# A decoder kernel on eight cores: the multiply of the differential heads by their rms moves from VectorE to GpSimd, and the order of the steps is laid out anew

## The chip, the cores and the metric

The kernel runs on the 8 cores of one Trainium2 chip. Each core works on 2 of the 16 batches and exchanges nothing with the others. The metric is the device time in microseconds (us) of the slowest core. In this text PE is TensorE, DVE VectorE, ACT ScalarE, POOL GpSimd and SP SyncE, which issues the transfers.

## What is computed

A decoder layer in fp32 on x (16, 256, 512) and a context of the same shape: differential self-attention, cross-attention and a feed-forward network (FFN) with ternary weights, each followed by an addition of its input and a layer norm. The part that the change touches, cut from the reference:

```python
q = (x @ Wq.T).reshape(B, T, H, 2, hd)      # H = 16, hd = 16
p1 = softmax(einsum('bthd,bshd->bhts', q1, k1) * scaling)
p2 = softmax(einsum('bthd,bshd->bhts', q2, k2) * scaling)
attn = einsum(p1, v) - lambda_full * einsum(p2, v)
rms = jax.lax.rsqrt(jnp.mean(attn * attn, axis=-1, keepdims=True) + EPS)
attn = attn * rms * subln_weight
attn = attn * (1.0 - LAMBDA_INIT)
return attn.reshape(B, T, H * 2 * hd) @ Wo.T
```

The cross-attention multiplies its weights (256 by 256, with biases) from the side of the 256 rows, so its 16 heads have 16 channels each and its softmax runs over 512 columns; the FFN rounds W_up, W_gate and W_down (2048 wide) to -1, 0 or 1 times the mean of their magnitudes, and computes (silu(x W_up) * (x W_gate)) W_down.

## The kernel before, in words

All work of a core is cut into steps, tuples of a kind, the batch b (0 or 1) and indices. A table TIMES gives each step a time on a scale of turns, a table LAG adds an offset for each kind on each engine, and the order of an engine is its steps sorted by the sum (timed_steps, ORDER). Nothing else sets the order: each engine goes through its own list, and semaphores (class Signal) make a step wait for what it needs. A step that stands too early in a list holds up all behind it on its engine. The banks of PSUM are handed out in the order of PE's list, so a product also waits until the last user of its bank has been read; while the turns run, all products but S share one bank, ps_f.

The attention stages run in turns, 16 for each batch in stage 1 (self-attention, 32 softmax maps for the two halves) and 32 in stage 2 (cross-attention, 16 heads); stage 1 of batch 0 comes first, then stage 1 of batch 1, stage 2 of batch 0 and stage 2 of batch 1, with projections and norms among the turns. A turn's steps are these:

- A: products of queries and keys on PE (L701 in stage 1, L706 in stage 2), of which DVE takes the row maxima (L1165, L1168). T: PE transposes the maxima (L714), DVE splits them (L1175, L1177), and SP writes them as a row into the operands (L592, mrow).
- S: the scores less their maxima on PE (L725, L730), in two halves. ACT takes the exponential (L945, area_prob), POOL subtracts the high part from the fp32 value to get the low half (SUB, L1011).
- AV: PE multiplies both halves by the values (L761, 16 weight tiles), ACT copies the result out (AVE, L957, sums).
- After every fourth turn of stage 1 DVE closes 4 heads (a quarter, q = 0 to 3, of both token blocks): R1 reciprocal and product (L1186, L1187), R1M the products by reciprocal and lambda (L1193, L1198), R1B squares, their sum and the mean (L1204 to L1206, tile msq). POOL raises msq to -0.5 (its own R1B step, L1020, tile rrms). R1N on DVE multiplies the heads by rrms (L1211); the heads lie in area_act as attn. When two quarters are done, ATP on PE transposes them (L779), ACT and DVE split the result (act_h, act_l) and the output projection follows. In stage 2, OTP does the same with heads that R2 on DVE closes (L1222, L1226).

Around them: W splits a weight into fp16 halves, the high on ACT (L848), the low on DVE (L1139; W 0 to 4 are the first products' weights, W_X and W_O those of the cross-attention and the output). QKP, VVP, K2P, V2P and Q2P are projections of three matmuls to each pair of tiles (L613: high by high, low by high, high by low); QK and QKL split their results (L897, L1082), VVL is L1088. XSL and CSL split the inputs (L1077, L1079). WD loads a piece of an FFN weight into area_act (SP, L556 and near), WA sums its magnitudes on ACT (L863), WR and WQ round and sign it (L874, L881); of the four stages of area_act the first are in the places where W_X and W_O lay. UGP, UG and UL are the FFN's up and gate half (L803), DN the down half, LN1S, LN2S, LN1N and LN2N the norms, whose rstd is a power on POOL (L1024, L1029).

## Time and profile before

| | us |
|---|---|
| median of 2 runs | 433.55 (433.32 to 433.78) |
| the profiled execution | 433.33 |
| its span, slowest core (4) | 431.4 |
| the spans of the 8 cores | 423.0 to 431.4 |
| PE busy in core 4 | 333.5, 77% |
| DVE busy | 292.1, 68% |
| ACT busy | 248.3, 58% |
| POOL busy | 221.5, 51% |

The profile is of one execution and of its slowest core. The span runs from the first to the last instruction of that core; the execution's own time is 1.9 us longer. A row of a timeline reads: start, duration, engine, line and operation, output <- inputs, the shape, xcount where several are put together, and in square brackets how long the engine had been idle and what released it. Matmuls overlap one another, so a matmul's duration is more than the distance to the next.

### The profile page before, as it was taken

What the parts mean: (1) busy time and instruction counts of PE and PEld (TensorE: products, weight loads), DVE (VectorE), ACT (ScalarE), POOL (GpSimd) and SP (SyncE); (2) the same over time, 40 slices, a digit from 0 to 9 for tenths busy, and PEclk for the clock granted to TensorE, in tenths of its full rate; (3) what the DMA queues carried; (4) which work ended last, traced back from release to release, by engine and by line L of the source; (5) the groups of instructions that cost most, each with busy time, mean ns of one, the idle gap of its engine ahead of it and who ended that gap; (6) DMA issues with size and microseconds to landing.
All of it is one profiled execution on the core that took longest, in us unless ns stands there. A gap on an engine that the chain in (4) does not pass through costs nothing.

```text
span 431.4 us, 8268 instructions; the slowest of 8 cores (423.0 to 431.4 us)
## 1 busy us (share of the span) xinstructions
PE 333.5 (77%) x3232; PEld 206.6 (48%) x3232; DVE 292.1 (68%) x518; ACT 248.3 (58%) x441; POOL 221.5 (51%) x134
## 2 busy tenths in 40 slices
PE   0693787976877657759699768488999889989994
PEld 0561465744444332424254434235666656468841
DVE  0568946597777889797676875767688750656642
ACT  1545368775963651574589799648885464024410
POOL 9500625766481872377476789729555569110000
PEclk9996678999999988577799899879999999999998
DMA  6879365857843704423023835811000000000001
GB/s 167 283 178 204 107 239 154 217 190 121 255 143 115 150 6 60 85 76 100 8 94 81 189 99 135 184 51 51 2 2 2 2 2 2 26 27 2 0 2 49
DMA packets 18424, 41.60 MB, mean 96 GB/s; under 512 B 3409, under 2 KB 9554, under 8 KB 18002
## 3 DMA queue, kind: packets, MB, share of 16 engines
q1 hardware_dynamic: 17808, 41.03, 36.0%
q8 instruction: 26, 0.43, 0.4%
q10 hardware_dynamic: 578, 0.04, 0.1%
q14 instruction: 12, 0.10, 0.1%
HBM read 33.59 MB, written 1.05 MB: 80 GB/s over the span
## 4 chain that ended last, share of the span: by engine, by line
PE 43%; DVE 23%; ACT 10%; issue 10%; DMA 9%; POOL 3%; SPq 2%; POOLq 0%; ACTq 0%; DVEq 0%
PE ps_f L613 9%; PE ps_f L803 5%; DVE mcol L1168 4%; PE ps_s L613 4%; ACT area_prob L945 4%; PE ps_v L761 3%; PE ps_a L803 3%; DMA area_ops<-qk_l 3%; PE ps_a L706 3%; PE ps_s L730 3%; PE ps_s L803 2%; DMA area_ops<-mrow 2%; DVE mcol L1165 2%; DMA hid<-in_xT 2%; POOL area_prob L1011 2%
## 5 line engine op out<-in xcount | busy, mean ns | idle before, releaser
L1011 POOL TENSOR_TENSOR area_prob<-area_prob 128x1024 f16<-128x1024 f32 x96 | 185.0, 1940 | 83.1 <-ACT area_prob L945 81.7
L945 ACT ACTIVATE area_prob<-ps_s 128x512 f32<-128x512 f32 x192 | 110.0, 622 | 21.6 <-PE ps_s L730 11.4
L1168 DVE TENSOR_REDUCE mcol<-ps_a 128x1 f32<-128x512 f32 x128 | 82.8, 683 | 19.3 <-PE ps_a L706 18.4
L761 PEld LDWEIGHTS ps_v<-values,area_prob 128*128 128x128 bf16 (+1 forms) x1536 | 56.0, 99 | 28.0 <-ACT sums L957 9.5
L761 PE MATMUL ps_v<-values,area_prob 128*128 128x33 f16 (+1 forms) x1536 | 58.9, 186 | 8.5 <-ACT sums L957 5.9
L706 PE MATMUL ps_a<-area_ops 126*128 126x512 f16 x128 | 52.6, 434 | 11.4 <-DVE mcol L1168 8.0
L730 PE MATMUL ps_s<-area_ops 128*128 128x512 f16 x128 | 49.3, 407 | 12.5 <-ACT area_prob L945 10.3
L1165 DVE TENSOR_REDUCE mcol<-ps_a 128x2 f32<-128x512 f32 x64 | 41.3, 684 | 12.1 <-PE ps_a L701 11.8
L957 ACT ACTIVATE sums<-ps_v 128x260 f32<-128x260 f32 (+1 forms) x48 | 19.7, 411 | 25.1 <-PE ps_v L761 24.9
L1020 POOL TENSOR_TENSOR rrms<-msq,small 128x8 f32<-128x8 f32 x8 | 13.5, 1692 | 37.5 <-DVE msq L1206 37.5
L803 PE MATMUL ps_f<-fx_l,w 128*128 128x256 f16 x144 | 32.4, 272 | 0.0
L803 PE MATMUL ps_f<-fx_h,w 128*128 128x256 f16 x144 | 32.4, 272 | 0.0
L725 PE MATMUL ps_s<-area_ops 128*128 128x256 f16 x128 | 23.7, 291 | 8.6 <-DMA area_ops<-mrow 6.1
L701 PE MATMUL ps_a<-area_ops 126*128 126x256 f16 x128 | 25.4, 300 | 6.2 <-DVE mcol L1165 4.5
L874 ACT ACTIVATE area_act<-area_act,small 128x1024 f32<-128x1024 f32 x24 | 28.5, 1187 | 0.4 <-DVE small L1152 0.4
L881 ACT ACTIVATE w<-area_act,round_col 128x1024 fp8e4<-128x1024 f32 x24 | 28.6, 1192 | 0.0
L1029 POOL TENSOR_TENSOR rstd<-var,small 128x1 f32<-128x1 f32 x4 | 2.2, 540 | 49.1 <-DVE var L1056 49.1
L863 ACT ACTIVATE area_act<-area_act 128x1024 f32<-128x1024 f32 x24 | 25.9, 1080 | 2.0 <-DMA area_act<-in_w_ffn 2.0
L706 PEld LDWEIGHTS ps_a<-area_ops 126*128 126x128 f16 x128 | 12.9, 102 | 26.2 <-DVE mcol L1168 16.5
L730 PEld LDWEIGHTS ps_s<-area_ops 128*128 128x128 f16 x128 | 11.9, 100 | 22.3 <-ACT area_prob L945 16.7
L1024 POOL TENSOR_TENSOR rstd<-var,small 128x1 f32<-128x1 f32 x8 | 4.4, 545 | 30.4 <-DVE var L1056 30.4
L613 PE MATMUL ps_s<-fx_h,wa_h 128*128 128x256 f16 x24 | 7.5, 313 | 14.5 <-DVE wa_l L1139 14.5
(205 smaller groups left out, 673.1 us busy)
## 6 DMA issues: line engine op xcount, KB each, us to landing
area_act<-in_w_ffn SPq DMA_DIRECT2D x48, 512.0 KB, 4.4
area_ops<-qk_h SPq DMA_DIRECT2D x32, 128.0 KB, 4.9
area_prob<-in_wa SPq DMA_DIRECT2D x4, 512.0 KB, 12.0
area_ops<-qk_l SPq DMA_DIRECT2D x16, 128.0 KB, 5.4
hid<-in_xT SPq DMA_DIRECT2D x2, 512.0 KB, 6.5
area_prob<-in_wa SPq DMA_DIRECT2D x1, 1024.0 KB, 14.7
hid<-in_ctx_in SPq DMA_DIRECT2D x2, 512.0 KB, 9.2
area_act<-in_wx SPq DMA_DIRECT2D x1, 1024.0 KB, 13.6
```

What stands on the lines that cost most here:

```text
L613: last = pe.matmul(dst, a, c, start=k == 0 and j == 0, stop=k == n - 1 and j == 2)
L706: last = pe.matmul(bank_a(s), q_op[0:ROWS_A, i * P:(i + 1) * P], k_op[0:ROWS_A, h * D:(h + 1) * D], start=True, stop=True)
L730: last = pe.matmul(bank(s), k_op[0:ROWS_B, h * D + kb * P:h * D + kb * P + P], q_op[0:ROWS_B, h * D:(h + 1) * D], start=True, stop=True)
L761: last = pe.matmul(ps_v[:, r * width:(r + 1) * width], part[:, col:col + P], rhs, start=start, stop=True, skip_group_check=True)
L803: last = pe.matmul(bank(s)[:, w * T:(w + 1) * T], w8[:, w, k * E + e * P:k * E + e * P + P], half[:, k * T:(k + 1) * T], start=k == 0 and ...
L863: act.activation(w_stage[i % STAGES], w_stage[i % STAGES], ACT.Abs, accum_out=part_sums[:, i // W_PIECES, i % W_PIECES:i % W_PIECES + 1])\
L874: act.activation(w_stage[n % STAGES], w_stage[n % STAGES], ACT.Copy, scale=inv_sc[:, w:w + 1], bias=ROUND)\
L881: act.activation(w8[:, w, piece * WCOLS:(piece + 1) * WCOLS], w_stage[n % STAGES], ACT.Sign, bias=round_col[:, 0:1], saturate=False).then_ ...
L945: act.activation(prob32[t % N32][:, half * BANK:(half + 1) * BANK], bank(s), ACT.Exp, scale=SCALE)\
L1011: pool.tensor_tensor(prob_lo[t % NPL], prob32[t % N32], prob_hi[t % N32], ALU.subtract)\
L1165: dve.tensor_reduce(mcol[:, g, 2 * n:2 * n + 2], bank_a(s).rearrange("p (t k) -> p t k", t=TB), AX.X, ALU.max).then_inc(a_free.sem, 1)
L1168: dve.tensor_reduce(mcol[:, g, n:n + 1], bank_a(s), AX.X, ALU.max).then_inc(a_free.sem, 1)
```

## The change

R1N is done by POOL where DVE did it: the same multiply with the same operands, on POOL behind its own power. The signal attn_done of DVE is split: heads_normed (POOL, R1N) is waited for by ATP, attn_done (R2) by OTP. DVE no longer waits for rms_done; POOL waits for it before its multiply. The power of the mean squares was POOL's work in the kernel before, and is still. Of the loads of the FFN weights the first waits for the split of the cross weights alone, and the third for that of the output weights; before, the first waited for both. TIMES and LAG have new numbers in most places. No buffer is added or removed. The code of before, then what is added:

```diff
--- before.py
+++ after.py
-    "DN 1 0 step": 3.44, "DN 1 1 step": 1.01, "W X": -0.37, "W O": -0.18, "W": -13.98, "W step": 1.12, "XS 0": -15.43,
+    "DN 1 0 step": 3.33, "DN 1 1 step": 0.97, "W X": 0.85, "W O": -0.18, "W": -13.98, "W step": 1.12, "XS 0": -17.55,
-    "WA ahead": 2.04, "WQ ahead": 0.38, "ATP 0 0": 14.17, "ATP 1 0": 36.53, "OTP 0 0": 54.16, "OTP 1 0": 89.54,
+    "WA ahead": 1.98, "WQ ahead": 0.65, "ATP 0 0": 14.17, "ATP 1 0": 36.53, "OTP 0 0": 52.47, "OTP 1 0": 89.48,
...
-        at(tm["WD"], ("WD", i))
+        at(tm["WD"] if i < STAGES // 2 else tm["WD half"], ("WD", i))
...
-        attn_done = Signal(sem("attn_done"), keys("dve", "R1N", "R2"))
+        heads_normed = Signal(sem("heads_normed"), keys("pool", "R1N"))
+        attn_done = Signal(sem("attn_done"), keys("dve", "R2"))
...
                         sp.wait_ge(w_lo.sem, w_lo.at(("W", W_X)))
+                    elif i == STAGES // 2:
                         sp.wait_ge(w_lo.sem, w_lo.at(("W", W_O)))
-                    elif STAGES <= i < n + STAGES:
+                    if STAGES <= i < n + STAGES:
...
-                        pe.wait_ge(attn_done.sem, attn_done.at(("R1N", b, 2 * half + 1)))
+                        pe.wait_ge(heads_normed.sem, heads_normed.at(("R1N", b, 2 * half + 1)))
...
+                elif kind == "R1N":
+                    b, q = s[1:]
+                    pool.wait_ge(rms_done.sem, rms_done.at(("R1B", b, q)))
+                    dst = attn_heads(q)
+                    pool.tensor_tensor(dst, dst, rrms[:, q % 2, :].rearrange("p (t h) -> p t h", t=TB).unsqueeze(3)
+                                       .to_broadcast([P, TB, 4, 32]), ALU.mult).then_inc(heads_normed.sem, 1)
...
-                elif kind == "R1N":
-                    b, q = s[1:]
-                    dve.wait_ge(rms_done.sem, rms_done.at(("R1B", b, q)))
-                    dst = attn_heads(q)
-                    dve.tensor_tensor(dst, dst, rrms[:, q % 2, :].rearrange("p (t h) -> p t h", t=TB).unsqueeze(3)
-                                      .to_broadcast([P, TB, 4, 32]), ALU.mult).then_inc(attn_done.sem, 1)
```

How the orders differ is shown at three places. Line numbers shift between the kernels: L1011 becomes L1018, L1020 L1027, L613 L620, L701 L708, L725 L732, L761 L768, L1139 L1150, L1082 L1093; the new multiply is L1032.

POOL in self-attention of batch 0, before:

```order
L1011 TENSOR_TENSOR area_prob<-area_prob 128x1024 x7
L1020 TENSOR_TENSOR rrms<-msq,small 128x8
L1011 TENSOR_TENSOR area_prob<-area_prob 128x1024 x4
L1020 TENSOR_TENSOR rrms<-msq,small 128x8
L1011 TENSOR_TENSOR area_prob<-area_prob 128x1024 x4
L1020 TENSOR_TENSOR rrms<-msq,small 128x8
```

and now:

```order
L1018 TENSOR_TENSOR area_prob<-area_prob 128x1024 x7
L1027 TENSOR_TENSOR rrms<-msq,small 128x8
L1018 TENSOR_TENSOR area_prob<-area_prob 128x1024
L1032 TENSOR_TENSOR area_act<-area_act,rrms 128x2x128
L1018 TENSOR_TENSOR area_prob<-area_prob 128x1024 x3
L1027 TENSOR_TENSOR rrms<-msq,small 128x8
L1018 TENSOR_TENSOR area_prob<-area_prob 128x1024
L1032 TENSOR_TENSOR area_act<-area_act,rrms 128x2x128
```

In batch 0 one subtraction stands between the power and the multiply; in batch 1's four quarters the multiply follows its power directly.

PE in the self-attention of batch 0, near 70 us of the profile, before (S of L725, A of L701, AV of L761, and L613 the first of twelve matmuls of QKP 1 2 0):

```order
L761 MATMUL ps_v<-values,area_prob 128x65 x16
L701 MATMUL ps_a<-area_ops 128x256 x2
L725 MATMUL ps_s<-area_ops 128x256 x4
L701 MATMUL ps_a<-area_ops 128x256 x4
L761 MATMUL ps_v<-values,area_prob 128x65 x16
L725 MATMUL ps_s<-area_ops 128x256 x4
L613 MATMUL ps_f<-fx_h,wa_h 128x256
```

and now, from the S ahead of it, the last of the twelve included:

```order
L732 MATMUL ps_s<-area_ops 128x256 x4
L708 MATMUL ps_a<-area_ops 128x256 x2
L620 MATMUL ps_f<-fx_h,wa_h 128x256
L620 MATMUL ps_f<-fx_l,wa_h 128x256
...
L620 MATMUL ps_f<-fx_h,wa_l 128x256
L708 MATMUL ps_a<-area_ops 128x256 x2
L768 MATMUL ps_v<-values,area_prob 128x65 x16
L732 MATMUL ps_s<-area_ops 128x256 x4
```

The twelve matmuls stood behind the second S and stand ahead of it now.

DVE at the start, the first splits, before:

```order
L1139 SCALAR_TENSOR_TENSOR wa_l<-area_prob,wa_h 128x1024 x3
L1082 SCALAR_TENSOR_TENSOR qk_l<-ps_s,qk_h 128x2x256
L1139 SCALAR_TENSOR_TENSOR wa_l<-area_prob,wa_h 128x1024
L1082 SCALAR_TENSOR_TENSOR qk_l<-ps_s,qk_h 128x2x256
L1139 SCALAR_TENSOR_TENSOR wa_l<-area_prob,wa_h 128x2048
L1082 SCALAR_TENSOR_TENSOR qk_l<-ps_s,qk_h 128x2x256
L1082 SCALAR_TENSOR_TENSOR qk_l<-ps_f,qk_h 128x2x256
```

and now:

```order
L1150 SCALAR_TENSOR_TENSOR wa_l<-area_prob,wa_h 128x1024 x2
L1093 SCALAR_TENSOR_TENSOR qk_l<-ps_s,qk_h 128x2x256
L1150 SCALAR_TENSOR_TENSOR wa_l<-area_prob,wa_h 128x1024
L1093 SCALAR_TENSOR_TENSOR qk_l<-ps_s,qk_h 128x2x256
L1150 SCALAR_TENSOR_TENSOR wa_l<-area_prob,wa_h 128x1024
L1093 SCALAR_TENSOR_TENSOR qk_l<-ps_s,qk_h 128x2x256
L1150 SCALAR_TENSOR_TENSOR wa_l<-area_prob,wa_h 128x2048
L1093 SCALAR_TENSOR_TENSOR qk_l<-ps_f,qk_h 128x2x256
```

Each of the last three weight splits stands behind one more split of a product. Further on in DVE's list the split of the output weights (wa_l<-area_act) stands ahead of that of the cross weights (wx_l) now, and was behind it.

Of smaller moves the orders show these. The steps of K2P 1 0 on PE stand one S and one A earlier, OTP 0 1 stands behind one A and one AV more, and OTP 0 0 earlier than before; the sums of magnitudes on ACT come one turn later; in FFN time single norms and loads move by one step. From the 366th microsecond of the profile on, PE's own order is the same.

## Rows read from the trace of the kernel before

**Rows 1.** The head of the page: the span, and busy time by engine.

```profile
span 431.4 us, 8268 instructions; the slowest of 8 cores (423.0 to 431.4 us)
PE 333.5 (77%) x3232; PEld 206.6 (48%) x3232; DVE 292.1 (68%) x518; ACT 248.3 (58%) x441; POOL 221.5 (51%) x134
```

**Rows 2.** Table of stretches, slowest core: us, PE, PEld, DVE, ACT, POOL busy, PE clock, DMA.

```profile
33.00:55.00 22.00, 11.91 (x58) 5.85 (x55) 19.55 (x32) 10.10 (x16) 6.71 (x3) 0.64 0.67 162
...
155.00:175.00 20.00, 13.29 (x76) 5.04 (x73) 18.75 (x36) 5.73 (x10) 9.24 (x5) 0.76 0.39 48
...
381.00:410.00 29.00, 27.80 (x267) 24.91 (x268) 18.61 (x42) 11.12 (x23) 0.54 (x1) 1.00 0.03 10
```

**Rows 3.** Groups by line: count | busy us, mean ns | idle before, releaser.

```profile
L1211 DVE TENSOR_TENSOR area_act<-area_act,rrms 128x256 f32<-128x256 f32 x8 | 9.7, 1207 | 0.8 <-POOL rrms L1020 0.8
...
L1020 POOL TENSOR_TENSOR rrms<-msq,small 128x8 f32<-128x8 f32 x8 | 13.5, 1692 | 37.5 <-DVE msq L1206 37.5
L1011 POOL TENSOR_TENSOR area_prob<-area_prob 128x1024 f16<-128x1024 f32 x96 | 185.0, 1940 | 83.1 <-ACT area_prob L945 81.7
L863 ACT ACTIVATE area_act<-area_act 128x1024 f32<-128x1024 f32 x24 | 25.9, 1080 | 2.0 <-DMA area_act<-in_w_ffn 2.0
```

**Rows 4.** Timeline of DVE, two of the multiplies.

```profile
80.20 0.42 DVE L1211 TENSOR_TENSOR area_act<-area_act,rrms 128x256 f32<-128x256 f32 x1
...
92.10 2.11 DVE L1211 TENSOR_TENSOR area_act<-area_act,rrms 128x256 f32<-128x256 f32 x1
```

**Rows 5.** Timeline of POOL at the same places.

```profile
92.03 7.63 POOL L1011 TENSOR_TENSOR area_prob<-area_prob 128x1024 f16<-128x1024 f32 x4
...
155.23 1.64 POOL L1020 TENSOR_TENSOR rrms<-msq,small 128x8 f32<-128x8 f32 x1 [2.99 <-DVE msq L1206]
156.84 7.63 POOL L1011 TENSOR_TENSOR area_prob<-area_prob 128x1024 f16<-128x1024 f32 x4
```

**Rows 6.** Timeline of DVE at the second quarter of batch 1.

```profile
156.91 2.11 DVE L1211 TENSOR_TENSOR area_act<-area_act,rrms 128x256 f32<-128x256 f32 x1 [0.80 <-POOL rrms L1020]
```

**Rows 7.** Timeline of PE, five places.

```profile
69.38 0.65 PE L761 MATMUL ps_v<-values,area_prob 128*128 128x65 f16 x16 [0.57 <-ACT sums L957]
72.49 0.60 PE L725 MATMUL ps_s<-area_ops 128*128 128x256 f16 x4 [2.45 <-DMA area_ops<-mrow]
...
73.52 0.42 PE L613 MATMUL ps_f<-fx_l,wa_h 128*128 128x256 f16 x1
...
94.87 0.65 PE L779 MATMUL ps_f<-ident,area_act 128*128 128x128 f32 x4 [1.72 <-DVE values L1088]
...
161.27 1.09 PE L761 MATMUL ps_v<-values,area_prob 128*128 128x65 f16 x16
...
243.19 0.38 PE L706 MATMUL ps_a<-area_ops 126*128 126x512 f16 x1 [2.89 <-DMA area_ops<-qk_l]
...
279.24 1.09 PE L779 MATMUL ps_f<-ident,area_act 128*128 128x128 f32 x4 [3.39 <-DVE area_act L1226]
280.12 0.63 PE L706 MATMUL ps_a<-area_ops 126*128 126x512 f16 x1
...
281.05 0.59 PE L730 MATMUL ps_s<-area_ops 128*128 128x512 f16 x1
```

**Rows 8.** Chain of waits at the start, in order of time: start, us, what.

```profile
24.51 2.62 PE ps_f L613 x24
27.13 3.02 PE ps_s L613 x14
...
43.01 2.26 DVE wa_l L1139
...
47.22 5.89 DMA area_act<-in_w_ffn
...
55.73 4.63 PE ps_f L613 x24
```

**Rows 9.** Timeline of DVE, the weight's split.

```profile
24.35 2.29 DVE L1139 SCALAR_TENSOR_TENSOR wa_l<-area_prob,wa_h 128x2048 f16<-128x2048 f32 x1 [1.11 <-ACT wa_h L848]
```

More of the change, by code:

```diff
@@ L91 @@
     "pe": {
-        "DN": -0.56, "FTP": 0.42, "S": -0.22, "V2P": -0.06, "WSP": 0.16, "OPP": 0.05, "UGP": -0.38, "A": 0.03,
-        "ATP": 0.1, "AV": 0.06, "K2P": -0.05, "OP2P": -0.06, "OTP": -0.23, "Q2P": 0.14, "QKP": -0.4, "T": 0.01,
-        "VVP": 0.1,
+        "DN": -0.42, "FTP": 0.42, "S": -0.24, "V2P": -0.06, "WSP": -0.54, "OPP": 0.03, "UGP": -0.1, "A": 0.03,
+        "ATP": 0.32, "AV": 0.16, "K2P": -0.13, "OP2P": -0.06, "OTP": 0.28, "Q2P": 0.14, "QKP": -0.48, "T": 0.03,
+        "VVP": 0.09,
     },
     "act": {
-        "S": 0.26, "AVE": 0.19, "QK": 0.11, "V2": 0.26, "K2": 0.15, "Q2": 0.48, "AT": 0.01, "OT": 0.05, "FT": 0.18,
-        "X1": -0.15, "UG": 0.16, "UL": 0.52, "W": -0.05, "CS": -0.33, "WA": 0.19, "XS": -1.28, "WQ": -0.34,
+        "S": 0.26, "AVE": 0.38, "QK": 0.15, "V2": -0.1, "K2": 0.15, "Q2": 0.61, "AT": 0.01, "OT": 0.1, "FT": 0.18,
+        "X1": 0.06, "UG": 0.19, "UL": 0.48, "W": -1.72, "CS": -0.33, "WA": 0.19, "XS": -1.35, "WQ": -0.39,
         "WR": -0.41,
@@ L101 @@
     "dve": {
[4 rows of a table removed]
[4 rows of a table added]
     },
     "pool": {
-        "SUB": 0.28, "R1B": -0.02, "FV": 1.14, "LN1S": 0.56, "LN2S": 0.12, "VONES": 0.1,
+        "SUB": 0.28, "R1B": -0.02, "FV": 1.14, "LN1S": 0.54, "LN2S": -0.02, "VONES": 0.38,
     },
     "sp": {
-        "T": 1.06, "WD": 0.36, "OPS": -0.97, "XC": 0.25, "FN": 1.53, "LOADX": -0.09, "LWO": 0.62, "XT": -0.36,
+        "T": 1.31, "WD": 0.36, "OPS": -1.12, "XC": 0.21, "FN": 1.53, "LOADX": -0.09, "LWO": -0.26, "XT": -0.71,
     },
@@ L292 @@
 LINKS = {"R1": 1, "R1M": 2, "R1B": 2, "R2": 1, "LN1S": 2, "LN2S": 2, "UG": 1, "FV": 2, "WSC": 4}
-assert [s[0] for s in keys("dve", "R1", "R1M", "R1B", "R1N")] == ["R1", "R1M", "R1B", "R1N"] * (NB * 4)
+assert [s[0] for s in keys("dve", "R1", "R1M", "R1B")] == ["R1", "R1M", "R1B"] * (NB * 4)
+assert [s[0] for s in keys("pool", "R1B", "R1N")] == ["R1B", "R1N"] * (NB * 4)
 def turn(s):
@@ L495, in head_sums, with attn_heads @@
             return sums[:, n % 2, 0:1040].rearrange("p (t h k) -> p t h k", t=TB, h=4)
+        def attn_heads(q):
+            return attn.rearrange("p (t h e) -> p t h e", t=TB, h=HEADS)[:, :, 4 * q:4 * q + 4, :]
         def token_block(m, tb):
@@ L1056, in layer_norm @@
                 dve.tensor_scalar(var[:, part, tb:tb + 1], mv[:, part, tb, 1:2], EPS, None, ALU.add).then_inc(ready.sem, 1)
-            def attn_heads(q):
-                return attn.rearrange("p (t h e) -> p t h e", t=TB, h=HEADS)[:, :, 4 * q:4 * q + 4, :]
             def lambdas():
```

38 rows, old and new, of tables (LAG, TIMES) are left out of this document.

## The prediction, made before the changed kernel ran

> **What bounds the kernel now.** I read the page's head first. The profiled execution took 433.33 us, of which its span is 431.4; the other 1.9 us lie around the span. It stands 0.2 us under the median of the runs, 433.55, so sums are made against 433.33. PE is busy 77% of the span, DVE 68%, POOL 51% [rows 1]: no engine is full over the whole, and the share alone settles nothing. The table of stretches shows that the limit changes [rows 2]. From 33 to 55 us, at the start of the self-attention, DVE is busy 19.55 of 22.00 us while PE has 11.91 and a mean granted clock of 0.64. From 155 to 175 us, in the second batch's self-attention, DVE has 18.75 of 20.00 and PE only 13.29. From 381 to 410 us, in the FFN, PE has 27.80 of 29.00, and there only PE counts. The change takes work from DVE in the stretch from 80 to 195 us, where DVE is the limit for part of the time.
>
> The groups by line show the work that moves [rows 3]: eight multiplies on DVE, 9.7 us together, 1207 ns each on the mean. POOL's power ahead of each takes 1692 ns, and POOL's 96 subtractions 1940 ns each. The mean of 1207 hides two kinds. At 80.20 a multiply took 0.42 us; at 92.10 one took 2.11 [rows 4]. POOL began a chain of four subtractions at 92.03 [rows 5], 0.07 us before the second of them; the multiply sits behind the first subtraction of it (7.63/4 = 1.91 us) and then does its 0.42. At 156.91 the same: 2.11 us beside a subtraction begun at 156.84 [rows 5, 6]. So 8 x 0.42 = 3.4 us of the 9.7 are work and 6.3 are waiting for POOL. The Trainium skill ("SBUF — State Buffer", section "Who interferes with whom") says that a VectorE instruction with two SBUF inputs contends with a GpSimd instruction that reads SBUF, and that one of them blocks fully; 2.11 against 0.42 us in these rows agrees. By that rule POOL's multiply could be blocked by DVE in turn, which is the third rival below.
>
> **What does not change.** POOL takes the power in both kernels, at the same line but for numbering; only the multiply changes engine. DVE no longer waits for the power; PE's transposition of the heads (ATP) waits for POOL's new signal. The rest is order.
>
> **The multiply on POOL.** No row shows POOL doing it. The nearest are the subtractions: 1.91 us for 128x1024 in the chain of four [rows 5], which by elements is 0.48 us for 128x256; from above stand the power, 1.69, and a whole subtraction, 1.94 [rows 3]. I take 0.6, near the first, since a multiply is an elementwise pass of two operands as the subtraction is, plus a little for its broadcast operand. The Trainium skill ("GPSIMD Engine Reference", section "3.1 Elementwise — side-by-side cycle accounting") has tensor_tensor 1.96 times slower on GpSimd than on VectorE, which speaks against the move; from 0.42 us it would make an estimate of 0.8, and the sum would differ by 0.1 or 0.2 us. POOL has room: eight times 0.6 is 4.8 us on an engine that is idle half the span.
>
> (a) *The multiply at 92.10.* DVE is the chain there. After it, PE's four transposes start at 94.87 [rows 7]. Now they wait for POOL: after the power POOL does one subtraction and then the multiply (the order of POOL shows it), 92.03 + 1.91 + 0.6 = 94.54. The transposes come 0.3 us earlier: **-0.3**, bounds 0 and -2.1 (if DVE's maxima behind it are what counts).
>
> (b) *The multiply at 156.91.* DVE idled 0.80 us for the power, then took 2.11 [rows 6]: 2.9 us go from DVE, and the maxima behind them, begun at 159.0, can start earlier. But POOL now has power and multiply ahead of its subtraction: that starts 0.6 later, near 157.4, and is done near 159.4; PE's product over the values at 161.27 [rows 7] needs it, and stands between row-maximum products in PE's order. I expect DVE to idle some 0.8 us there: 2.9 - 0.8 = **-2.1**, bounds 0 and -2.9.
>
> (c) *The other six*, 9.7 - 2 x 2.11 = 5.5 us, lie where DVE has idle time behind them, the chain running over PE, ACT or a transfer. I take **-0.4**, bounds 0 and -5.5.
>
> (d) *POOL is later for others.* Where the multiply stands directly ahead of a subtraction that ACT and PE wait for, up to 0.6 us a time. Four stand so in the second batch; one of them, in my reading, on the path before 155 us, half of it: **+0.3**, bounds 0 and +2.4 (four of 0.6).
>
> **The new order.** (e) *PE around 70 us.* PE is idle 2.45 us before the S product at 72.49, for the transfer of the row maxima [rows 7]. Behind it stood twelve projection matmuls (QKP 1 2 0), and they ran at the lower of the two levels of the clock, 1.2 GHz, 0.42 us in the record of each. In the new order they stand ahead of that S. Their ring bank is free by then, so they run in the wait: PE does 24 such matmuls in 2.62 us at 2.4 GHz [rows 8], so 12 are 1.3 us that leave PE's path behind it, and twice that at the level they had; 2.4 of it fit into the wait. I take **-2.0**, bounds 0 (the chain there is the transfer, and what follows is DVE's) and -2.4.
>
> (f) *PE at 243.19.* It idled 2.89 us for the transfer of qk_l [rows 7]; the product that feeds it (K2P 1 0) stands one S and one A earlier now. **-0.4**, bounds 0 and -0.8.
>
> (g) *PE at 279.24.* PE idled 3.39 us for DVE's normalised heads before the transposes of L779; the A and the AV behind them took from 280.12 to 281.05 [rows 7]. They stand ahead of the transposes now and fill the wait: **-0.9**, bounds 0 and -0.9.
>
> (h) *The start.* DVE's splits of the weights each stand behind one more split of a product. The split at 24.35 (2.29 us) [rows 9] fed PE's value product at 27.13, which in the chain follows PE's own work without idling [rows 8]. Now a split of 0.68 stands ahead; it can begin when its product is over and ACT has read it, by my estimate near 25.2, so the weight's split ends near 28.2 instead of 26.6, and PE starts 1.1 us late. In the next part the chain is: the last weight's split 43.01, the load of the FFN's weight issued at 47.22, ACT and DVE behind it, PE's QKP 1 0 at 55.73 [rows 8]. The lag of 1.1 partly goes into idle time there, partly comes back by the other order of the last two splits (the one for the output weights stands first now, the one for the cross weights behind ScalarE's exponentials). I take **+1.0**, bounds 0 and +7.5. The upper one: if PE's pause of 1.1 us at 27 brings the 1.2 GHz that stood behind the pause of 2.45 at 70 us, the 24 matmuls of the value product take twice their 3.02/14 = 0.216 us, 5.2 more in all, beside 1.1 for the pause and 1.2 for the later load at 47.22.
>
> (i) *The FFN.* From 366 us on PE's order is the same, and before, a few loads and signs stand one turn later, in the cover of PE and ACT: 0. If that cover went it would cost one pass of ACT over a weight, 1.08 us [rows 3].
>
> Sum: -0.3 - 2.1 - 0.4 + 0.3 - 2.0 - 0.4 - 0.9 + 1.0 = -4.8; 433.33 - 4.8 = **428.5 us**.
>
> **Rivals.** *First: DVE is the path more often than I allow.* If (a), (b) and the six others count for two thirds of the 12 us of multiplies and wait (9.7 + 0.8 = 10.5, so 7.0 instead of 2.8), the time is 424.3. For it: DVE at 18.75 of 20.00 from 155 us. Against: 5.5 us of the multiplies lie where DVE has gaps.
>
> *Second: the gains are given back.* The clock of PE sinks where it waits, 0.64 from 33 to 55 us [rows 2], and a wait that is filled at 70 us may just end at the same transfer. With (e), (f), (g) at 0 and (b) at -0.9 the sum is -0.9 + 1.0 - 0.3 - 0.4 + 0.3 = -0.3: 433.0.
>
> *Third: POOL is the new wait.* If the multiply takes 1.9 us on POOL, the upper bound, because DVE's two-operand instructions block it, the transposes at 94.87 start at 95.8 (+0.9 instead of -0.3), (b) is near -0.8 and (d) four times as dear, +1.2: the sum is +0.9 - 0.8 - 0.4 + 1.2 - 2.0 - 0.4 - 0.9 + 1.0 = -1.4, 431.9.
>
> *Fourth, the slower side: the start.* The low clock in the value product, (h) at +7.5: 433.33 - 5.8 + 7.5 = 435.0. It decides from a loss of 5.8 us on, that is, when QKP 1 0 begins after 61.5 instead of 55.73. For it: PE's pause at 70 us was followed by the low clock. Against: the pause at 27 us is under half as long.
>
> **How the numbers follow.** Forecast (426.5 to 431) 0.5; more from DVE (421.5 to 426.5) 0.2; given back or POOL's wait (431 to 434) 0.2; the start (434 to 437) 0.1. Two per cent is 8.7 us and about what a measurement of this kernel can tell from no change: faster means under 424.9, slower above 442.2. Faster gets the first rival's half and a tail of the forecast's bounds, 0.23 in all; slower needs a mishap that no row bears, 0.05; the same 0.72. The range leaves out 0.1 at each end: 421.5 to 435.5.
>
> **What would show it.** DVE without the multiplies, some 282 us busy, and POOL 225 to 230, the multiply's group near 0.6 us: above 1.2 the third rival holds. The transposes behind the fourth head group no more than 0.3 us ahead; DVE's maxima around 157 us without the 2.11. PE's wait before S near 70 us filled by twelve L620 matmuls at 0.27 us. PE's value product from 28.3 us: at 0.38 a record I am right, at twice that spacing the fourth rival is. QKP 1 0 near 56.7. The forecast is wrong if the time is outside 426.5 to 431.

## The result

The changed kernel takes 0.9878 of the time of the kernel before (95% interval 0.9848 to 0.9907); its median is 430.0 us over 26 runs, beside 436.35 us over 25 runs of before. In some executions a part of the cores runs at a lower granted clock and takes longer: the ratios and the means of spans below leave these out and the medians don't, and the profiles of move_only and wa_back are of such executions. On the profiled execution's 433.33 us the ratio makes 428.0. Timed once more beside other kernels (below, after_again) the ratio was 0.9889 (0.9826 to 0.9951). The profiled execution took 427.56 us:

```profile
span 425.4 us, 8267 instructions; the slowest of 8 cores (420.5 to 425.4 us)
PE 330.6 (78%) x3232; PEld 204.6 (48%) x3232; DVE 278.3 (65%) x510; ACT 247.6 (58%) x441; POOL 224.5 (53%) x142
```

These are the head lines that answer to [rows 1]. The span is 6.0 us shorter. DVE lost 13.8 us of busy time where the eight multiplies had 9.7, so 4 us went from other instructions of DVE, though this is another core (2) than before (4). POOL gained 3.0 only.

The same three stretches as in [rows 2], in the same columns:

```profile
33.00:55.00 22.00, 12.02 (x56) 5.98 (x55) 18.84 (x28) 8.92 (x12) 5.29 (x2) 0.63 0.68 168
...
155.00:175.00 20.00, 12.49 (x61) 4.51 (x61) 17.28 (x32) 6.20 (x12) 8.79 (x7) 0.75 0.49 93
...
381.00:410.00 29.00, 29.00 (x255) 23.30 (x252) 17.05 (x37) 10.90 (x22) 0.00 (x0) 1.00 0.00 1
```

A stretch of fixed limits slides over the work when a kernel gets shorter, so these lines tell only that no other engine came to be the busiest in any of the three.

All instructions of the new multiply on POOL (least, median and greatest duration in ns):

```profile
L1032 POOL TENSOR_TENSOR area_act<-area_act,rrms x8: 614/615/619, 78.9 to 189.2; 128x256 f32<-128x256 f32 x8
```

The timeline of POOL at the second quarter of batch 0 and of batch 1, which answers to [rows 5]:

```profile
88.56 1.65 POOL L1027 TENSOR_TENSOR rrms<-msq,small 128x8 f32<-128x8 f32 x1 [3.53 <-DVE msq L1217]
90.17 1.89 POOL L1018 TENSOR_TENSOR area_prob<-area_prob 128x1024 f16<-128x1024 f32 x1
92.03 0.61 POOL L1032 TENSOR_TENSOR area_act<-area_act,rrms 128x256 f32<-128x256 f32 x1
92.60 5.59 POOL L1018 TENSOR_TENSOR area_prob<-area_prob 128x1024 f16<-128x1024 f32 x3
...
153.36 1.64 POOL L1027 TENSOR_TENSOR rrms<-msq,small 128x8 f32<-128x8 f32 x1 [2.99 <-DVE msq L1217]
155.08 0.61 POOL L1032 TENSOR_TENSOR area_act<-area_act,rrms 128x256 f32<-128x256 f32 x1
155.66 7.45 POOL L1018 TENSOR_TENSOR area_prob<-area_prob 128x1024 f16<-128x1024 f32 x4
```

PE waits for it at one place of note, the transposes that answer to 94.87 of [rows 7]:

```profile
92.79 0.63 PE L786 MATMUL ps_f<-ident,area_act 128*128 128x128 f32 x4 [0.53 <-POOL area_act L1032]
```

The power of before at this place:

```profile
90.42 1.65 POOL L1020 TENSOR_TENSOR rrms<-msq,small 128x8 f32<-128x8 f32 x1 [5.16 <-DVE msq L1206]
```

The transposes start 4.23 us after the power (88.56 to 92.79); before it was 4.45 (90.42 to 94.87), in all eight cores of both profiles. The 0.3 us of the forecast are 0.2.

**Where the time went, by milestones.** The slowest core is another one in each execution and the cores differ by 5 to 8 us, so I took instructions that stand once in a place (a row of maxima L1175/L1186, mean squares L1206/L1217, a copy of a result L957/L964), read their start in all eight cores of the profiled execution, and averaged the distance from one to the next over the eight. Numbers of quarters and copies count both batches, from 1. "After" is two executions, the second that of after_again; the standard deviation over the cores is up to 2 us in the first two lines, up to 1.1 in the next two and under 0.7 in the others, so a mean is known to some 0.6, 0.4 and 0.2 us.

| stretch, us | before | move only | order only | after |
|---|---|---|---|---|
| start to the first row of maxima | 35.3 | 35.2 | 36.2 | 36.4, 37.0 |
| from there to the 5th copy | 33.0 | 33.7 | 35.2 | 34.1, 35.0 |
| 5th copy to the mean squares of quarter 2 | 18.5 | 17.5 | 16.0 | 15.8, 15.9 |
| (in it, quarter 1 to quarter 2) | 15.6 | 14.7 | 13.7 | 13.5, 13.6 |
| mean squares of quarter 2 to those of 3 | 12.7 | 13.1 | 12.9 | 13.1, 13.3 |
| quarter 4 to quarter 5 | 23.1 | 23.1 | 22.4 | 22.2, 22.2 |
| 27th copy to the 10th row of maxima | 16.0 | 13.8 | 15.5 | 13.8, 13.9 |
| 10th row to the mean squares of quarter 7 | 4.0 | 4.0 | 4.6 | 4.6, 4.6 |
| 32nd copy to the mean squares of quarter 8 | 7.4 | 7.2 | 5.5 | 5.3, 5.4 |
| 36th copy to the 15th row of maxima | 48.7 | 48.8 | 48.3 | 48.4, 48.3 |
| 46th copy to the last power | 73.2 | 73.2 | 73.2 | 73.2, 73.2 |

In the new order the transposition behind the tenth row stands one maximum (0.6 us) earlier, so that the line from the 27th copy has 0.6 less and the one behind it 0.6 more for that; the two together are 20.0, 17.8, 20.1, 18.4 and 18.4 us. In the same way VectorE is one maximum further at the 5th copy, which takes 0.6 from the line behind that copy and adds it ahead; from quarter 1 to quarter 2, between two steps of VectorE itself, the gain is 2.1 us.

Four things stand out. The line from the 27th copy holds the forecast's term (b). Quarter 1 to quarter 2, and the 32nd copy to quarter 8, are gains of about 2 us each, all of which is there with the order alone; of the first the move alone has 1.0, of the second 0.2. Quarter 4 to quarter 5 is shorter by another 0.7 to 0.9, with the order and not with the move. The line from the 36th copy holds the places of (f) and (g), and there is 0.3 to 0.4 in it. From the 46th copy on, the last 73 us are the same to a tenth.

### The profile page after: what moved, and what is told of

Its sections match the earlier page's. It is cut to its first block, busy times and chain, and to the rows that moved or that the text cites. A ratio compares the mean times of both kernels' runs of the same rounds, so it can differ in the third digit from the quotient of the medians.

```text
span 425.4 us, 8267 instructions; the slowest of 8 cores (420.5 to 425.4 us)
## 1 busy us (share of the span) xinstructions
PE 330.6 (78%) x3232; PEld 204.6 (48%) x3232; DVE 278.3 (65%) x510; ACT 247.6 (58%) x441; POOL 224.5 (53%) x142
## 4 chain that ended last, share of the span: by engine, by line
PE 41%; DVE 21%; ACT 12%; issue 10%; DMA 9%; SPq 3%; POOL 3%; POOLq 0%; ACTq 0%; DVEq 0%
PE ps_f L620 9%; PE ps_f L810 6%; ACT area_prob L952 4%; DVE mcol L1179 4%; PE ps_v L768 3%; DMA area_act<-in_wa 3%; PE ps_a L810 3%; DMA area_ops<-qk_l 3%; PE ps_s L737 3%; PE ps_s L810 2%; PE ps_s L620 2%; SPq L583 2%; DMA hid<-in_xT 2%; PE ps_a L713 2%; ACT area_act L881 2%
## 5 line engine op out<-in xcount | busy, mean ns | idle before, releaser
L1018 POOL TENSOR_TENSOR area_prob<-area_prob 128x1024 f16<-128x1024 f32 x96 | 183.4, 1925 | 80.4 <-ACT area_prob L952 79.0
L768 PEld LDWEIGHTS ps_v<-values,area_prob 128*128 128x128 bf16 (+1 forms) x1536 | 55.7, 99 | 25.3 <-ACT sums L964 10.6
L768 PE MATMUL ps_v<-values,area_prob 128*128 128x33 f16 (+1 forms) x1536 | 58.8, 186 | 8.5 <-ACT sums L964 6.5
L713 PE MATMUL ps_a<-area_ops 126*128 126x512 f16 x128 | 50.9, 414 | 10.5 <-DVE mcol L1179 7.1
L737 PE MATMUL ps_s<-area_ops 128*128 128x512 f16 x128 | 47.6, 395 | 12.8 <-ACT area_prob L952 10.4
L732 PE MATMUL ps_s<-area_ops 128*128 128x256 f16 x128 | 24.6, 297 | 11.5 <-ACT area_prob L952 6.6
L1027 POOL TENSOR_TENSOR rrms<-msq,small 128x8 f32<-128x8 f32 x8 | 13.5, 1691 | 35.9 <-DVE msq L1217 32.2
L708 PE MATMUL ps_a<-area_ops 126*128 126x256 f16 x128 | 25.3, 306 | 7.9 <-DVE mcol L1176 5.8
L964 ACT ACTIVATE sums<-ps_v 128x260 f32<-128x260 f32 (+1 forms) x48 | 19.4, 405 | 16.5 <-PE ps_v L768 16.5
L713 PEld LDWEIGHTS ps_a<-area_ops 126*128 126x128 f16 x128 | 12.7, 100 | 23.6 <-DVE mcol L1179 17.1
L708 PEld LDWEIGHTS ps_a<-area_ops 126*128 126x128 f16 x128 | 12.5, 106 | 15.3 <-DVE mcol L1176 8.7
## 6 DMA issues: line engine op xcount, KB each, us to landing
area_prob<-in_wa SPq DMA_DIRECT2D x4, 512.0 KB, 12.7
area_act<-in_wx SPq DMA_DIRECT2D x1, 1024.0 KB, 15.5
```

What stands on the lines that cost most here:

```text
L708: last = pe.matmul(bank_a(s)[:, tb * T:(tb + 1) * T], q_op[0:ROWS_A, i * T + tb * P:i * T + tb * P + P], k_op[0:ROWS_A, i * T:(i + 1) * T] ...
L713: last = pe.matmul(bank_a(s), q_op[0:ROWS_A, i * P:(i + 1) * P], k_op[0:ROWS_A, h * D:(h + 1) * D], start=True, stop=True)
L737: last = pe.matmul(bank(s), k_op[0:ROWS_B, h * D + kb * P:h * D + kb * P + P], q_op[0:ROWS_B, h * D:(h + 1) * D], start=True, stop=True)
L768: last = pe.matmul(ps_v[:, r * width:(r + 1) * width], part[:, col:col + P], rhs, start=start, stop=True, skip_group_check=True)
L1018: pool.tensor_tensor(prob_lo[t % NPL], prob32[t % N32], prob_hi[t % N32], ALU.subtract)\
```

## The experiments

Each kernel was timed against before on one chip. Beside the ratio stands a finer measure, the mean of the eight cores' spans (median over the runs compared) less that of before on the same chip; its uncertainty (one standard error, from the spread of the runs) is 0.3 to 0.7 us. Before stood at 428.3, 428.4 and 429.0 us on the three chips.

| kernel | ratio to before, 95% | mean of spans against before, us |
|---|---|---|
| move_only | 0.9967 (0.9922 to 1.0012) | -1.6 |
| order_only | 0.9985 (0.9940 to 1.0031) | -1.9 |
| start_before | 0.9891 (0.9846 to 0.9936) | -6.1 |
| one_input | 1.0000 (0.9954 to 1.0046) | -1.1 |
| after_again | 0.9889 (0.9826 to 0.9951) | -4.3 |
| qkp_back | 0.9878 (0.9823 to 0.9934) | -4.2 |
| late_back | 0.9873 (0.9827 to 0.9919) | -4.8 |
| pool_tiny | 0.9899 (0.9844 to 0.9955) | -4.9 |
| r1_back | 0.9847 (0.9814 to 0.9879) | -5.7 |
| wa_back | 0.9866 (0.9820 to 0.9912) | -4.6 |
| dve_reduce | 0.9898 (0.9865 to 0.9931) | -4.0 |
| start_pool | 0.9849 (0.9811 to 0.9887) | -7.5 |

In one_input, dve_reduce and pool_tiny the rms factor is left out of all or most of the output.

**move_only and order_only.** The move with the old tables of times, and the new tables with the multiply on DVE.

```diff
 # move_only: the changed kernel's code, TIMES and LAG of before
+    "R1N": 1.38, "WD half": 1.25
 # order_only: the code of before, TIMES and LAG of the changed kernel
+    "R1N": 2.13
```

> The multiply on POOL, with the times and lags of the kernel before (the multiply's own time from the new table, so that it stands behind its power with at most one subtraction between; the loads of the FFN weights wait as in the new code). Theory of the prediction: the move alone is worth its terms (a) to (d), -0.3 - 2.1 - 0.4 + 0.3 = -2.5 us, a ratio of 0.994 to before. Rival: the move is worth the greater part of the whole change, about -5 us, ratio 0.988, since two maxima stretches and two port waits shrink with it. Rival: the move is worth nothing without the new order, ratio 1.000.

> The new times and lags, with the multiply still on DVE at its old time. Theory of the prediction: the order alone is worth (e) to (h), -2.0 - 0.4 - 0.9 + 1.0 = -2.3 us, ratio 0.995. Rival, from the two profiles: (f) and (g) gave nothing and the start cost 2.4 us, so that the order alone is worth -2.3 + 2.4 = 0, ratio 1.000.

Measured: 0.9967 and 0.9985, -1.6 and -1.9 us in the mean of the spans, where the theory had -2.5 and -2.3. Neither alone can be told from no change by its ratio; together they make 0.9878. In the mean of the spans -1.6 and -1.9 add to -3.5, beside -4.3 for the whole; with an uncertainty of 0.6 on each that doesn't show that they need each other. The rival that the move is worth 5 us is out, the one that it is worth nothing without the order is not what the milestones say: 2.2 of the 16.0 us from the 27th copy go with the move alone. The order's -1.9 has the size of the theory and not its reasons, as the experiments below show.

**dve_reduce and one_input.** What the multiply cost on DVE: work, or waiting for POOL? The first reads one operand by a reduction of the same elements, the second by a multiply with a constant.

```diff
-                    dve.tensor_tensor(dst, dst, rrms[:, q % 2, :].rearrange("p (t h) -> p t h", t=TB).unsqueeze(3)
-                                      .to_broadcast([P, TB, 4, 32]), ALU.mult).then_inc(attn_done.sem, 1)
+                    dve.tensor_reduce(squares[:, 0:8].rearrange("p (t h) -> p t h", t=TB), dst, AX.X, ALU.add)\
+                        .then_inc(attn_done.sem, 1)     # dve_reduce
+                    dve.tensor_scalar(dst, dst, 1.0, None, ALU.mult).then_inc(attn_done.sem, 1)     # one_input
```

> The kernel before, with the multiply on DVE replaced by a multiply of the same 128x256 elements by the constant 1, which reads one operand from SBUF in place of two; it leaves the rms factor out of the output. It still waits for POOL's power. If the lost time of the two multiplies of 2.11 us is a wait for POOL because of the second operand, these take 0.3 to 0.45 us everywhere and 3.4 us of waits go from DVE's path: ratio 0.992 to 0.996. If a running subtraction blocks DVE whatever it reads, they stay at 2.1 us at two places, ratio 1.000.

> The kernel before with the multiply on DVE replaced by a reduction of the same 128x256 elements, one operand from SBUF, to a scratch row; the rms factor is left out of the output. It waits for POOL's power as the multiply did. If the long multiplies (2.11 us) wait for POOL's running subtraction because DVE uses the shared port for its second operand, all eight take 0.42 us, and the stretch from the 27th copy of a result to the tenth row of maxima, 15.4 to 16.0 us with the multiply on DVE and 13.8 with it on POOL, falls by 1.7 us (a wait of 0.8 for the power stays). If DVE is blocked whatever it reads, 2.1 us stay and so does the stretch.

All instructions of the line, first in one_input, then in dve_reduce (least, median, greatest ns):

```profile
L1211 DVE TENSOR_SCALAR area_act<-area_act x8: 282/1458/1976, 78.7 to 196.0; 128x256 f32<-128x256 f32 x8
```

```profile
L1211 DVE TENSOR_REDUCE squares<-area_act x8: 407/410/420, 81.7 to 195.3; 128x8 f32<-128x256 f32 x8
```

The reduction takes 0.41 us at all eight places of every core, beside POOL's subtractions or not. The multiply by a constant takes 0.28 alone and 1.98 beside one. The two at the second quarter of batch 0, in one_input, DVE and then POOL:

```profile
92.37 1.98 DVE L1211 TENSOR_SCALAR area_act<-area_act 128x256 f32<-128x256 f32 x1
```

```profile
92.30 5.64 POOL L1011 TENSOR_TENSOR area_prob<-area_prob 128x1024 f16<-128x1024 f32 x3
```

POOL began 0.07 us earlier, and DVE waited 5.64/3 = 1.88 us less that. By its expectation the rival held (ratio 1.0000, -1.1 us in the mean of the spans), that DVE is blocked whatever it reads; dve_reduce refutes that too. My reason "because of the second operand" was too narrow: an operand from SBUF alone doesn't free DVE, the kind of instruction counts. That agrees with the Trainium skill ("SBUF — State Buffer", section "Who interferes with whom"), where a tensor_scalar may enter a mode that uses the shared ports of VectorE and contends, and a tensor_reduce on trn2 never does. No run here shows in which mode the multiply by a constant ran; that it took 0.28 us alone, where the two-operand multiply takes 0.42, fits a faster one.

dve_reduce is 4.0 us faster than before in the mean of the spans (ratio 0.9898), with the multiply's slot, its 0.41 us and its wait for the power all still on DVE, and the stretch from the 27th copy to the 10th row of maxima falls from 16.0 to 14.0, where the theory had 1.7 us less. It shows that the waits for POOL inside the multiplies were what DVE paid at that place, and not their work. The whole of it, 4.0, is more than the 1.6 that move_only gained. Move_only pays something back on POOL (0.4 us from quarter 2 to quarter 3), but the milestones of dve_reduce account for some 2.5 us only, and where the rest comes from is open.

**pool_tiny.** The price of the multiply on POOL.

```diff
+                    dst = dst[:, :, :, 0:1]
                     pool.tensor_tensor(dst, dst, rrms[:, q % 2, :]...unsqueeze(3), ALU.mult)
```

> The changed kernel with POOL's multiply cut to the first of the 32 elements of each head, so that 31 of 32 elements of each head lack the rms factor. Theory of the prediction: the multiply's 0.6 us on POOL costs 0.3 at (d) and a little of (b), some 0.5 to 0.9 us in all, so that this kernel is 0.5 to 0.9 us faster than the changed one. Rival: POOL's multiply is free, within 0.3 us. Rival: it is dear, 2 us or more.

Measured: 0.7 us under after_again in the mean of the spans, with an uncertainty of 0.5 on the one and 0.3 on the other; neither that nor the ratio can tell. The milestones are sharper: the stretch from quarter 2 to 3 is 12.7 us (13.1 to 13.3 with the multiply), the one from the 27th copy 13.3 (13.8 to 13.9). So 0.4 to 0.6 us each at the two places where PE waits for POOL's chain, as forecast in kind. By these two stretches the multiply is not free, and nothing near 2 us shows.

**start_before.** Before's order until 2.9 turns on every engine.

```diff
+for eng, lag in LAG_START.items():     # TIMES and LAG of before
+    first = sorted((x for x in START_STEPS if x[0] + lag.get(x[1][0], 0) < 2.9), key=lambda x: x[0] + lag.get(x[1][0], 0))
+    first = [s for _, s in first]
+    ORDER[eng] = first + [s for s in ORDER[eng] if s not in set(first)]
```

> The changed kernel, but with the order of the kernel before on every engine until 2.9 turns (all weight splits, the first products, the first loads), the new order behind it. Theory of the prediction, (h): the new start costs 1.0 us, so this has a ratio of 0.9855 to before, where the changed kernel has 0.9878. Rival, from the profiles (the first quarter's mean squares come 2.4 us later in the changed kernel, median of the 8 cores): it costs 2.4 us, ratio 0.982. Rival: what the start loses is made good by the wait for the row maxima at 70 us, ratio 0.9878 again.

Measured: -6.1 us in the mean of the spans, beside -4.3 for after_again on another chip; the start costs 1 to 2 us. The first line of the milestones (35.4 us in this kernel, 36.4 and 37.0 after, 36.2 in order_only) gives 0.8 to 1.6. Since one such mean is known to 0.6 only, take them all: the six kernels with the old start have 35.2 to 36.1 us, the eight with the new 36.2 to 37.1, and the two means are 1.2 apart. The ratio of the slowest core, 0.9891, doesn't show it: its interval is wider than the effect. Part of the cause is what was forecast. The chain of waits at the start, core 4 of the changed kernel:

```profile
22.54 0.69 DVE qk_l L1093
23.23 2.21 DVE wa_l L1150
25.45 0.14 issue
25.58 5.35 PE ps_s L620 x24
```

PE waits for the weight's split, and the split for the one of a product. The first matmul of the value product, in core 4 of the changed kernel:

```profile
25.58 0.38 PE L620 MATMUL ps_s<-wa_h,fx_h 128*128 128x512 f16 x1 [1.08 <-DVE wa_l L1150]
```

This pause of 1.08 us is there in all eight cores of the changed kernel and in none of before; it is the 1.1 us of the forecast. (That it starts at 25.58 and not at 28.3 is another matter: in this core the first load had taken 3.5 us less than in core 4 of before.) The 24 matmuls of the value product take 5.35 us, 0.22 each, as before (3.02/14 = 0.216, [rows 8]): no low clock, and the fourth rival is out. Another part was not forecast. In core 2, the slowest:

```profile
26.30 14.18 DMA area_act<-in_wa
...
40.51 2.01 ACT wa_h L855
42.52 0.02 issue
42.54 2.35 DVE wa_l L1150
...
47.09 2.29 DVE wx_l L1150
```

The output weight's split now stands ahead of the cross weight's in ACT's list, but its load is still issued behind the other weight's, at 26.3 us, and lands at 40.5; ACT idles 5.0 us for it, with the split of the other weight queued behind.

**qkp_back and late_back.** The steps of (e), and of (f) and (g), put back on PE alone.

```diff
+ORDER['pe'].remove(('QKP', 1, 2, 0))     # qkp_back: behind S 0 1 8 1
+ORDER['pe'].insert(ORDER['pe'].index(('S', 0, 1, 8, 1)) + 1, ('QKP', 1, 2, 0))
+# late_back, in the same way: K2P 1 0 behind A 0 2 57, OTP 0 1 behind S 1 2 4 1
```

> The changed kernel with the twelve matmuls QKP 1 2 0 put back behind the S that waits for the row maxima, on PE alone. Theory of the prediction, (e): 2.0 us are given back, ratio 0.9925 where the changed kernel has 0.988, and the mean of the cores' spans is 2 us above it. Rival: what follows hangs on the transfer and on DVE, nothing is given back, the mean of the spans within 0.5 us.

> The changed kernel with K2P 1 0 put back behind one S and one A more, and OTP 0 1 put back ahead of the A and the AV, on PE alone. Theory of the prediction, (f) and (g): 0.4 + 0.9 = 1.3 us are given back. Rival, from the milestones of the two profiles, where the lead of the changed kernel does not grow between 200 and 290 us: nothing, the mean of the spans within 0.5 us.

Measured: 424.2 and 423.6 us in the mean of the spans, 424.1 for the changed kernel. Nothing is given back by either; the rival holds both times, with an uncertainty of some 0.7 us on each difference. For (e) the stretch around it settles it: from the 5th copy to quarter 2 qkp_back has 15.5 us, the changed kernel 15.8. The reason is in part in the trace of before, in the other cores: the wait of 2.45 us [rows 7] is that of core 4. In seven of the eight cores the same wait of the same kernel is 0.73 to 2.76 us, 1.24 in the middle, and the eighth idles 1.29 for ACT instead. The shortest, core 5 of before:

```profile
64.32 0.60 PE L725 MATMUL ps_s<-area_ops 128*128 128x256 f16 x4 [0.73 <-DMA area_ops<-mrow]
```

The page shows the slowest core, and a long wait at this place can be one reason why a core is the slowest. And with the twelve matmuls ahead of it the wait is not gone. In four of the eight cores of the changed kernel PE still idles 1.1 to 2.0 us for the transfer, as here in core 5, and the mean over the cores is 0.71, where qkp_back has 0.57:

```profile
72.82 0.60 PE L732 MATMUL ps_s<-area_ops 128*128 128x256 f16 x4 [1.28 <-DMA area_ops<-mrow]
```

For (f) and (g) PE's waits in the changed kernel are these:

```profile
237.31 0.58 PE L713 MATMUL ps_a<-area_ops 126*128 126x512 f16 x1 [2.98 <-DMA area_ops<-qk_l]
...
272.80 0.63 PE L786 MATMUL ps_f<-ident,area_act 128*128 128x128 f32 x4 [2.77 <-DVE area_act L1231]
```

The first was 2.89 us and is 2.98 (2.8 to 3.1 in all cores of both): an earlier product didn't bring the transfer in earlier against PE. The second was 3.39 and is 2.77, in every core; the A and the AV moved in front of it and 0.6 us of the wait are filled, but late_back, with 3.39 again, is no slower.

**wa_back.** A trial for the gain between quarter 1 and quarter 2.

```diff
-    "WA": 2.34, "WA step": 1.03, "WA ahead": 1.98
+    "WA": 2.29, "WA step": 0.96, "WA ahead": 2.04
```

> The changed kernel with the three times of the sums of magnitudes and of the loads behind them (WA, WA step, WA ahead) as before, so that ACT has them one turn earlier and SP issues the loads earlier. From the profiles: from the fifth copy of a result (AVE 4) to the second quarter's mean squares lie 18.1 to 18.5 us with the old order and 15.5 to 16.0 with the new, though the twelve matmuls of QKP 1 2 0 were put back without effect. Theory: the loads issued ahead of the row maxima's transfer hold it up; with WA as before the stretch is 17.5 or more and the mean of the spans 1.5 to 2 us up. Rival: another edit does it, the stretch stays at 16.

The stretch is 15.8 us, and against before the mean of the spans is -4.6, where the changed kernel has -4.3. The rival holds: it is another edit of the order. qkp_back has 15.5, start_before 15.9, r1_back 15.7, so neither the twelve matmuls, nor the start, nor the loads behind the sums of magnitudes are the source. The traces say where the time went, not which step did it: from quarter 1 to quarter 2 DVE idles 4.9 us in before and 2.6 in order_only, and what shrank is its wait for PE's products of queries and keys (3.7 and 1.7 us). A candidate stands in PE's order behind the S at 72.49. There before has 12 projection matmuls, two matmuls of A, 12 more, the AV and two of A; qkp_back has the 24 together, then all four of A, then the AV, and is otherwise the same near there. The changed kernel too has all four of A ahead of that AV. A kernel with only these put back wasn't run, so the cause stays open.

**r1_back.** A trial for the gain from the 32nd copy to quarter 8.

```diff
+ORDER['dve'].remove(('R1', 1, 3))
+ORDER['dve'].insert(ORDER['dve'].index(('A', 0, 2, 31)) + 1, ('R1', 1, 3))
```

> The changed kernel with R1 of the last quarter of batch 1 put back behind the 32nd row maximum on DVE (as before), nothing else. From the profiles: between ACT's copy of the last result of self-attention and the mean squares of that quarter lie 7.3 us in the kernels with the old order and 5.3 us in those with the new, with the move or without. Theory: this one place in DVE's order does it, since R1M's products then run between POOL's subtractions; the stretch is 7.3 again, and the mean of the spans is 2 us above the changed kernel's. Rival: only the 0.6 us of the one maximum come back. Rival: another edit of the order does it, and the stretch stays at 5.3.

The stretch is 5.2 us, and my theory falls: DVE's order is not it. (The mean of the spans is 1.4 us under that of after_again, on another chip; that is about twice its uncertainty and has no cause that I know.) The timeline tells what differs. POOL and then DVE, core 4 of before:

```profile
184.09 0.38 POOL L1017 MEMSET values<- 128x64 f16 x1 [3.02 <-PE ps_v L761]
184.20 6.58 POOL L1011 TENSOR_TENSOR area_prob<-area_prob 128x1024 f16<-128x1024 f32 x3
```

```profile
186.76 2.26 DVE L1193 TENSOR_TENSOR area_act<-area_act,rec 128x512 f32<-128x512 f32 x1
189.06 2.00 DVE L1198 SCALAR_TENSOR_TENSOR area_act<-area_act,small 128x256 f32<-128x256 f32 x1
```

and core 4 of the changed kernel:

```profile
172.72 3.75 POOL L1018 TENSOR_TENSOR area_prob<-area_prob 128x1024 f16<-128x1024 f32 x2
176.40 0.38 POOL L1024 MEMSET values<- 128x64 f16 x1
176.51 4.19 POOL L1018 TENSOR_TENSOR area_prob<-area_prob 128x1024 f16<-128x1024 f32 x2
```

```profile
179.47 1.78 DVE L1204 TENSOR_TENSOR area_act<-area_act,rec 128x512 f32<-128x512 f32 x1
181.28 0.48 DVE L1209 SCALAR_TENSOR_TENSOR area_act<-area_act,small 128x256 f32<-128x256 f32 x1
```

Before, POOL's memset of the ones beside the values stood one subtraction earlier and held POOL 3.02 us for PE; three subtractions then ran in a row over DVE's products. Now one of them runs ahead of the memset, and two are left. In core 4 the second product takes 0.48 us instead of 2.00; over the cores it is not always the same product that waits, but the three products of this quarter (L1187, L1193, L1198) together take 5.0 us in the mean of the eight cores of before, and 3.1 in the changed kernel. That is nearly all of the 2.0 us. All four kernels with the old place of the memset (before, move_only, one_input, dve_reduce) have 4.9 to 5.0 us in these products and 7.2 to 7.4 in the stretch; all ten with the new place have 5.2 to 5.7 in the stretch, and the slowest of them there, wa_back, has 3.5 in the products. That DVE waits less for POOL there is so shown; that the memset's place is what did it is argued from the rows, as a kernel with this one step moved wasn't run.

**start_pool.** The two finds put together: before's start, and POOL's multiply of quarter 6 behind the subtraction for which PE waits.

```diff
+ORDER['pool'].remove(('R1N', 1, 1))     # and the start as in start_before
+ORDER['pool'].insert(ORDER['pool'].index(('SUB', 1, 1, 11)) + 1, ('R1N', 1, 1))
```

> The changed kernel with the start's order as before (until 2.9 turns) and POOL's multiply of the second quarter of batch 1 one subtraction later, behind SUB 1 1 11, for which PE waits. Theory: against the changed kernel the start gives 1.0 to 1.3 us and the multiply's 0.5 us off PE's wait: the mean of the cores' spans 1.5 to 1.8 us below the changed kernel's (424.1 on the last chip, 4.3 under before), ratio 0.985 for the slowest core. Rival: the two do not add up, no more than 1 us.

Measured: 421.6 us in the mean of the spans, -7.5 against before and 3.2 less than the changed kernel's own difference of -4.3; the ratio of the slowest core is 0.9849. The 3.2 is twice the forecast, but it compares two chips: beside r1_back and wa_back, timed with it, the kernel is 1.7 and 2.8 us faster. The stretch from the 27th copy is 13.1 us, 0.7 under the 13.8 of the changed kernel, where 0.5 was forecast. The start to the first row of maxima is 36.1, only 0.3 under the changed kernel's in this one profile. By the mean of the spans this kernel is faster than both; by the slowest core it is faster than before, and its interval overlaps that of the changed kernel.

## Why the prediction came out, and which steps did not

The predicted 428.5 us stands beside 428.0 by the ratio, and the sum of -4.8 beside -5.3 by the first ratio, -4.8 by the second and -4.3 by the mean of the spans of after_again. The first rival's 424.3, the second's 433.0 and the fourth's 435.0 did not come. But the total is better than its terms: several missed, and what they missed came back elsewhere.

- POOL's multiply at 0.6 us: measured 0.61 at all eight places. The way of it, elements of the subtraction and a little more, held. The third rival needed 1.9 us; in the changed kernel none of the 64 was blocked, though in move_only one was in each core (the last section).
- (b), -2.1: shown. The stretch that holds it lost 2.2 us with the move alone. The multiply's wait went, and DVE then idled for PE, for which I had allowed 0.8 us. The timeline of DVE in the changed kernel:

```profile
154.16 3.07 DVE L1179 TENSOR_REDUCE mcol<-ps_a 128x1 f32<-128x512 f32 x5
158.86 8.55 DVE L1179 TENSOR_REDUCE mcol<-ps_a 128x1 f32<-128x512 f32 x14 [1.64 <-PE ps_a L713]
```

  The idle time is 1.64 us, of which 0.5 is POOL's multiply ahead of the subtraction, by pool_tiny and start_pool. In the changed kernel the two lines together fell by 1.6, in move_only by 2.2, so -2.1 is at the upper end. Of the reading behind it, that a long multiply waits for POOL, dve_reduce is the proof; that there are two kinds of multiply was too simple, since four of the eight in core 4 of before took between 0.9 and 1.6 us.
- (a), -0.3: the transposes come 0.2 us earlier behind the power, yet the stretch is 0.4 to 0.6 us longer, and 12.7 again in pool_tiny. The step was right for PE's transposes and left out that the three subtractions behind the multiply come 0.6 us later: the term should have been +0.4 or more and not -0.3.
- (c) and (d), -0.4 and +0.3: too small to be told apart. From quarter 1 to quarter 2, where one of the six other multiplies lies, move_only is 1.0 us shorter than before and dve_reduce 0.3.
- (e), -2.0: refuted by qkp_back. The failed step is the pricing from "PE is idle 2.45 us before the S product at 72.49": it is one core's wait, taken for the kernel's, and with the matmuls ahead of it PE still waits for that transfer in half of the cores.
- (f) and (g), -1.3: not borne out by late_back, which is 0.5 us faster with them undone, about its uncertainty. In (f) the wait is as long as before; in (g) it is 0.6 us shorter, and no time came of it.
- (h), +1.0: measured 1.2 at the first row of maxima, 1.8 in the mean of the spans. The split behind the split and PE's pause of 1.1 us are there as forecast, and the low clock did not come; ACT's idle time for the late load of the output weight was missed, though the order showed its split moved ahead.
- (i), 0: held, 73.2 us in all.
- Not in the sum at all: -2.1 us from quarter 1 to quarter 2, of which 2.0 with the order alone, cause open; -2.0 from the 32nd copy, from the order; and -0.9 from quarter 4 to quarter 5, from the order, its cause open too. They stand in for (e), (f) and (g). That the total fitted is in good part luck: of -4.8 us, 3.3 were terms that gained nothing.
- In the first rival the "12 us of multiplies and wait" should be the 10.5 of its own bracket; its time is worked out from 10.5 and stands.

## What to carry to other kernels

A long duration of a cheap VectorE instruction can hide a wait, as 2.11 us beside 0.42 did here: compare its shortest record with its longest before pricing it. Then ask whether the waiting can be avoided without a move, by a form that doesn't wait or by what GpSimd runs beside it: a reduction in the same slot, which doesn't do the multiply's work, gained no less here than the move to the other engine, and 2 us came from three products that wait less for GpSimd after a change of order alone. Price a wait from all cores, not from the slowest, which may be the slowest because its waits happened to be long. And average the distance between fixed instructions over all cores, since effects of 0.5 us show there that a ratio of the slowest core cannot hold.
